# Pairwise products of 26 fields: the first packed piece of weights on other engines, tile 0's stores with one wait each, and a fourteenth tile of x ahead of them

## The chip, the core and the metric

The kernel runs on one core of one Trainium2 chip. The core has five engines that run their own instruction streams and meet at semaphores: TensorE (PE in the profile, PEld its weight loads), VectorE (DVE), ScalarE (ACT), GpSimd (POOL) and SyncE (SP), which here issues nearly all transfers. Transfers are carried out by 16 DMA engines. The metric is the device time of one execution in microseconds (us), lower is better: 242.55 us, the median of 3 runs of the kernel before (241.95 to 243.21).

## The reference: what is computed

`x` is 2048 x 26 x 32 (rows, fields, numbers per field), `W` 325 x 32 x 32 and `b` 325 x 32, one matrix and one bias for each pair of fields i < j.

```python
_I, _J = np.triu_indices(FIELD_SIZE, k=1)
v_i = x[:, i_idx, :]
v_j = x[:, j_idx, :]
t = jnp.einsum('bpd,ped->bpe', v_i, W) + b[None, :, :]
return t * v_j
```

So every row gets 325 x 32 = 10,400 output numbers, float32, 85.2 MB in all, against 9.3 MB of inputs.

## The kernel before

The 2048 rows are 16 tiles of 128 rows. `W` lies as W_stack, 128 partitions x 10,400 columns; pairs with the same first field i lie together. The fields are grouped into 11 units (`UNITS`), each at most 1024 columns, so that one unit fits one of three PSUM slots of two banks.

Precision comes from two parts of each number: a high part rounded to fp32r (a cast) and a low part, the rest (a subtraction). x is split into `x_parts` (high and low of each field side by side), turned by TensorE against an identity (`turns`, into `turned`) and copied to `x_stack` in seven half groups (`stack`). In W_stack high and low parts of a row of W stand on different partitions, so one product sums them all.

For a tile and a unit TensorE adds the bias with matmuls against `ones` (`bias`), then multiplies x_stack by the unit's columns of W_stack (`products`). VectorE multiplies the slot by x's later fields into `out_sb` (`multiply`). For two units in each tile ScalarE copies the slot to `t_sb` (`copy`) and GpSimd multiplies there; in tile 0 these are units 4 and 8, later 1 and 6. `out_sb` is two buffers, so tile t can be written only when tile t-2 is stored.

W itself comes in two ways. Units 0, 2 and 10 come as 128 rows (`load_w`), get a high part from ScalarE (`w_high`) and a low part from VectorE (`w_low`); unit 10's both come from VectorE (`w_both`). The eight others (`SPREAD`) come packed, as four pieces of 128 x 512 columns (`load_pack`): GpSimd makes a piece's high and low part (`pack_high`, `pack_low`), TensorE spreads it over the partitions with a selector (`pick`, zeros and identity columns) into a slot (`parts`), and ScalarE copies the slot to W_stack. Piece j serves two of the eight units; its high and low part lie in columns of W_stack that are filled later (units 8 and 9), so pieces 2 and 3 wait until TensorE has read pieces 0 and 1.

The order on each engine is written out by hand. SyncE's queue is: tile 0 of x, weights and pieces, x up to `RING` tiles (13 buffers), and then for each tile its stores in the order of a list (`FIRST` for tile 0, `SECOND`, `THIRD`, `STORES` later) with one more x load behind each tile's stores. Every store waits until VectorE and GpSimd have done all of their units up to the store's own (`vec_units`, `gps_units`); a store that waits holds all behind it.

Of the kernel before, what the change touches and what calls it, by code (L numbers as in the profile page):

```python
# [5 lines left out]
F, D, P, BANK = 26, 32, 128, 512  # L6
# [39 lines left out]
def pairwise_bilinear_kernel(nc: bass.Bass, x: bass.AP, W: bass.AP, W_packed: bass.AP, b: bass.AP, out: bass.AP):  # L46
# [8 lines left out]
    NU = len(UNITS)  # L55
    SLOTS, T_BANKS, RING = 3, 2, 13

# [38 lines left out]
    SECOND = [(2, 7, 12), (4, 5, 7), (4, 12, 14), (5, 4, 5), (5, 14, 15), (7, 2, 4), (9, 0, 2), (9, 15, 17), (10, 17, F - 1)]  # L96
    FIRST = [(0, 8, 9), (0, 10, 11), (1, 7, 8), (1, 11, 12), (2, 9, 10), (3, 6, 7), (3, 12, 13), (4, 5, 6), (4, 13, 14),
             (5, 4, 5), (5, 14, 15), (7, 2, 4), (7, 15, 17), (8, 1, 2), (8, 17, 18), (9, 0, 1), (10, 18, F - 1)]
    CHUNKS = [(4, 15), (0, 4), (15, F - 1)]
# [27 lines left out]
    with ctx:  # L127
# [18 lines left out]

        pick = sb("pick", [P, PARTS, 6, D], fp32r)

        b_sb = t_sb[0][:, 0:BANK]
        warm = t_sb[1][:, 0:BANK // 2].bitcast(bf16)  # L150
        slot = [ctx.enter_context(nc.psum_tensor(f"slot{s}", [P, 2 * BANK], fp32)) for s in range(SLOTS)]
        turned = [ctx.enter_context(nc.psum_tensor(f"turned{s}", [P, BANK], fp32)) for s in range(T_BANKS)]

        W_raw = out_sb[1]
# [63 lines left out]
        @block.sync  # L218
        def _(sp):
            load_x(sp, 0)  # L220
            load_w(sp, 1)
            load_pack(sp, 0)
            load_pack(sp, 1)
            load_w(sp, 2)
            load_pack(sp, 2)
            load_x(sp, 1)
            load_pack(sp, 3)
            load_w(sp, 3)
            for t in range(2, RING):
                load_x(sp, t)  # L230
            for t in range(TILES):
                for u, lo, hi in stores_of(t):
                    a, z = first_col(lo), first_col(hi)
                    sp.wait_ge(vec_done, vec_units(t, u))
                    if gps_units(t, u):
                        sp.wait_ge(gps_done, gps_units(t, u))
                    sp.dma_start(bass.AP(out.tensor, t * P * COLS + a, [[COLS, P], [1, z - a]]),
                                 out_sb[t % 2][:, a:z]).then_inc(stored[t % 2][chunk_of[lo]], 16)
                if t + RING < TILES:
                    load_x(sp, t + RING)  # L240
            for h in range(2):
                for c in range(len(CHUNKS)):
                    sp.wait_ge(stored[h][c], 16 * chunk_stores(TILES + h, c))

        @block.gpsimd
        def _(pool):
# [6 lines left out]
            for n, at in enumerate(B_AT):  # L253
# [5 lines left out]
            pool.wait_ge(ident_set, 2)  # L259
            nc.gpsimd.tensor_copy(pick[:, :, 2:4, :], ident[:, :].rearrange("p (c d) -> p c d", c=PARTS).unsqueeze(2)  # L260
                                  .to_broadcast([P, PARTS, 2, D])).then_inc(pick_set, 1)
# [43 lines left out]

            pack_high(0)
            pack_low(0)
            for j in range(1, PACKS):
# [27 lines left out]
        def _(act):  # L336
# [39 lines left out]
            w_high(0)  # L376
            w_high(1)
            stack(0, 0)
            stack(0, 1)
            parts(1)  # L380
            w_high(2)
            parts(3)
# [29 lines left out]
        def _(dve):  # L412
            nc.vector.memset(warm.bitcast(fp32), 0.0).then_inc(warm_set, 1)  # L413
            dve.wait_ge(warm_set, 1)
            for q in (0, 4):
                nc.vector.tensor_copy(pick[:, :, q:q + 2, :], warm[:, 0:2 * P].rearrange("p (c q d) -> p c q d", c=PARTS, q=2)
                                      ).then_inc(pick_zero, 1)
            dve.wait_ge(ident_set, 2)
# [58 lines left out]
            w_low(0)  # L477
            w_low(1)
            multiply(0, 0)
            w_low(2)  # L480
            x_low(1)
            x_low(2)
            multiply(0, 1)
# [5 lines left out]
            multiply(0, 6)  # L489
            multiply(0, 7)  # L490
            w_both(3)
            multiply(0, 9)
# [9 lines left out]
        def _(pe):  # L502
# [64 lines left out]
            def parts(u):  # L567

                k, n = SPREAD.index(u), USES.index(("parts", u))
                free(n)  # L570
                j = 2 * k // PARTS
                pe.wait_ge(pack_high_done, j + 1)
                for part in range(2):
                    if part:
                        pe.wait_ge(pack_low_done, j + 1)
                    for h in range(2):
                        q = (2, 0)[part]
                        done = nc.tensor.matmul(slot[n % SLOTS][:, h * BANK:(h + 1) * BANK],  # L578
                                                pick[:, (2 * k + h) % PARTS, q:q + 4, :].rearrange("p r d -> p (r d)"),
                                                pack(part, j), start=part == 0, stop=part == 1)  # L580
                done.then_inc(parts_out, 1)
# [29 lines left out]
            first(0)  # L611
            pe.wait_ge(pick_zero, 2)
            pe.wait_ge(pick_set, 1)
            parts(1)
            finish(0, 0)
            parts(3)
            first(1)
            finish(0, 1)
            first(2)
            finish(0, 2)  # L620
            turns(1)
            parts(4)
# [77 lines left out]
```

## Time and profile before

| what | value |
|---|---|
| median of 3 runs | 242.55 us (241.95 to 243.21) |
| the profiled execution, its own time | 242.95 us |
| its span, first to last instruction | 241.2 us |
| busy: PE, DVE, ACT, POOL | 198.8, 181.3, 163.2, 141.5 us |
| moved | 94.68 MB, mean 393 GB/s |
| granted TensorE clock (mean) | 0.962 |
| chain that ended last | transfers 34%, PE 31%, DVE 11%, ACT 9%, issue 6% |

Shares of busy time are over the whole span, which has three parts: about 40 us in which weights are made and tile 0 is computed, a long middle, and an end without compute. The chain is what ended last, followed back from the end. The transfer share is the mean over 16 engines; it can read a little over 1.

### The profile page before, as it was taken

How to read it: one execution, taken by the hardware profiler on the slowest of the kernel's cores; microseconds unless marked ns; L12 is line 12 of the kernel's file. 1: busy time of each engine (PE TensorE's matmuls, PEld its weight loads, DVE VectorE, ACT ScalarE, POOL GpSimd, SP SyncE). 2: the span in 40 equal slices, each digit the busy share in tenths (PEclk: the TensorE clock that was granted, in tenths of full speed). 3: DMA queues.
4: the chain of work that ended last, by engine and by line, in shares of the span. 5: the costliest groups of instructions: out<-in, count | busy, mean ns of one | idle time of the engine just before them, and what ended most of it. 6: DMA issues, size and time to landing. Idle time of an engine off the chain costs nothing.

```text
span 241.2 us, 3591 instructions
## 1 busy us (share of the span) xinstructions
PE 198.8 (82%) x1140; PEld 147.6 (61%) x1162; DVE 181.3 (75%) x358; ACT 163.2 (68%) x267; POOL 141.5 (59%) x173
## 2 busy tenths in 40 slices
PE   8769998999999999999897997979796979793000
PEld 3346776867677777777675775848485757572000
DVE  3988777889798989898887878879696968786000
ACT  7639696969696969696959494958778595930000
POOL 3734857767677676858575676766565656252000
PEclk9999999999999999999999999999999999999555
DMA  7999958999999999999999999999999999999960
GB/s 235 383 410 403 341 220 317 406 412 362 414 420 419 430 436 425 426 431 424 417 432 423 429 413 459 398 437 415 453 404 435 422 439 413 433 416 434 424 274 21
DMA packets 14562, 94.68 MB, mean 393 GB/s; under 512 B 1616, under 2 KB 2640, under 8 KB 10960
## 3 DMA queue, kind: packets, MB, share of 16 engines
q1 hardware_dynamic: 14256, 93.94, 94.4%
q10 hardware_dynamic: 288, 0.52, 0.7%
q8 instruction: 9, 0.15, 0.2%
q14 instruction: 9, 0.07, 0.1%
HBM read 9.26 MB, written 85.20 MB: 392 GB/s over the span
## 4 chain that ended last, share of the span: by engine, by line
DMA 34%; PE 31%; DVE 11%; ACT 9%; issue 6%; DVEq 0%
DMA out_dram<-out_sb 33%; PE slot L548 14%; PE slot L540 12%; DVE out_sb L455 7%; ACT x_stack L361 5%; ACT t_sb L369 3%; PE turned L533 3%; DMA t_sb<-in_L_rec_b_dram 2%; PE slot L578 2%; DVE W_stack L439 1%; DVE x_parts L427 1%; ACT W_stack L348 1%; DVE bias_rows L476 1%; DVE t_sb L474 0%; DVE t_sb L466 0%
## 5 line engine op out<-in xcount | busy, mean ns | idle before, releaser
L455 DVE TENSOR_TENSOR out_sb<-slot,x_sb 128x544 f32<-128x544 f32 (+8 forms) x336 | 166.5, 564 | 35.3 <-PE slot L548 22.8
L548 PE MATMUL slot<-W_stack,x_stack 128*128 128x512 f32 (+15 forms) x560 | 137.6, 360 | 1.2 <-DVE W_stack L439 1.2
L361 ACT ACTIVATE x_stack<-turned 64x512 fp32r<-64x512 f32 (+1 forms) x220 | 119.6, 544 | 14.4 <-PE turned L533 11.3
L540 PE MATMUL slot<-bias_rows,ones 128*128 128x512 bf16 (+1 forms) x314 | 104.8, 382 | 15.6 <-DVE out_sb L455 13.5
L300 POOL TENSOR_TENSOR out_sb<-t_sb,x_sb 128x576 f32<-128x576 f32 (+3 forms) x64 | 80.9, 1285 | 61.4 <-ACT t_sb L369 61.4
L548 PEld LDWEIGHTS slot<-W_stack,x_stack 128*128 128x128 f32 x560 | 95.0, 192 | 14.8 <-issue 1.6
L533 PE MATMUL turned<-ident_r,x_parts 128*128 128x128 f32 (+1 forms) x208 | 72.9, 395 | 2.3 <-DVE x_parts L427 1.5
L540 PEld LDWEIGHTS slot<-bias_rows,ones 128*128 128x128 bf16 x336 | 30.1, 97 | 47.1 <-DVE out_sb L455 19.6
L369 ACT ACTIVATE t_sb<-slot 128x1024 f32<-128x1024 f32 x32 | 32.8, 1026 | 31.7 <-PE slot L548 31.3
L533 PEld LDWEIGHTS turned<-ident_r,x_parts 128*128 128x128 f32 (+1 forms) x208 | 39.7, 196 | 3.5 <-DVE x_parts L427 1.4
L279 POOL TENSOR_TENSOR x_parts<-x_sb,x_parts 128x256 fp32r<-128x256 f32 (+2 forms) x45 | 34.1, 759 | 3.4
L272 POOL CAST x_parts<-x_sb 128x256 fp32r<-128x256 f32 (+2 forms) x45 | 18.3, 408 | 0.0
L348 ACT ACTIVATE W_stack<-slot 128x1024 fp32r<-128x1024 f32 x8 | 8.1, 1025 | 4.9 <-PE slot L578 4.9
L285 POOL CAST W_stack<-out_sb 128x512 fp32r<-128x512 f32 x4 | 2.8, 707 | 10.9 <-PE slot L578 7.2
L578 PE MATMUL slot<-W_stack,pick 128*128 128x512 f32 x32 | 9.1, 406 | 0.0
L508 PE MATMUL slot<-t_sb 128*128 128x512 bf16 x26 | 7.5, 451 | 1.2 <-DVE t_sb L413 1.2
L289 POOL TENSOR_TENSOR W_stack<-out_sb,W_stack 128x512 fp32r<-128x512 f32 x4 | 6.1, 1524 | 0.3
L578 PEld LDWEIGHTS slot<-W_stack,pick 128*128 128x128 f32 x32 | 5.7, 189 | 0.9
L508 PEld LDWEIGHTS slot<-t_sb 128*128 128x128 bf16 x26 | 2.8, 114 | 4.9 <-issue 2.1
L439 DVE TENSOR_TENSOR W_stack<-out_sb,W_stack 64x512 fp32r<-64x512 f32 (+1 forms) x4 | 4.3, 1101 | 0.1
L433 DVE CAST x_stack<-turned 64x512 fp32r<-64x512 f32 x4 | 2.8, 689 | 0.1
L464 DVE CAST bias_rows<-t_sb 128x512 bf16<-128x512 f32 x1 | 0.4, 428 | 2.9 <-DMA t_sb<-in_L_rec_b_dram 2.9
(23 smaller groups left out, 16.1 us busy)
## 6 DMA issues: line engine op xcount, KB each, us to landing
out_dram<-out_sb SPq DMA_DIRECT2D x12, 2816.0 KB, 19.6
out_dram<-out_sb SPq DMA_DIRECT2D x13, 1504.0 KB, 18.9
out_dram<-out_sb SPq DMA_DIRECT2D x13, 880.0 KB, 20.0
x_sb<-in_r_x_dram SPq DMA_DIRECT2D x16, 416.0 KB, 9.1
out_dram<-out_sb SPq DMA_DIRECT2D x3, 1280.0 KB, 8.5
out_dram<-out_sb SPq DMA_DIRECT2D x3, 720.0 KB, 7.3
out_dram<-out_sb SPq DMA_DIRECT2D x3, 576.0 KB, 8.1
out_dram<-out_sb SPq DMA_DIRECT2D x2, 784.0 KB, 8.2
```

Source lines behind the costliest of these rows:

```text
L272: nc.gpsimd.tensor_copy(high, src).then_inc(high_done, 1)
L279: nc.gpsimd.tensor_tensor(low, src, high.bitcast(fp32), ALU.subtract).then_inc(low_done, 1)
L300: last = nc.gpsimd.tensor_tensor(out_sb[t % 2][:, a:a + w], t_sb[n % 2][:, at:at + w], x_sb[t % RING][:, i + 1:F, :].rearrange("p f d -> p ...
L348: nc.scalar.activation(W_stack[:, unit_at[u]:unit_at[u] + unit_cols[u]], slot[USES.index(("parts", u)) % SLOTS][:, :], ACT.Copy).then_inc( ...
L361: done = nc.scalar.activation(*stack_views(t, h, k), ACT.Copy)
L369: nc.scalar.activation(t_sb[n % 2][:, 0:w], slot[use_of(t, u) % SLOTS][:, 0:w], ACT.Copy).then_inc(copied, 1)
L455: last = nc.vector.tensor_tensor(out_sb[t % 2][:, a:a + w], slot[use_of(t, u) % SLOTS][:, at:at + w], x_sb[t % RING][:, i + 1:F, :].rearra ...
L508: nc.tensor.matmul(slot[0][:, 0:BANK], warm[:, 0:P], warm, start=True, stop=True)
L533: done = nc.tensor.matmul(turned[j % T_BANKS][0:n, at:at + P], x_parts[t % 2][:, i:i + n // (2 * D), :, :] .rearrange("p f r d -> p (f r d ...
L540: nc.tensor.matmul(slot[use_of(t, u) % SLOTS][:, lo:hi], ones[:, n, :], bias_rows[:, 0:hi - lo], start=True, stop=False)
L548: done = nc.tensor.matmul(slot[use_of(t, u) % SLOTS][:, a:z], x_stack[:, place[i] * P:(place[i] + 1) * P], W_stack[:, unit_at[u] + a:unit_ ...
L578: done = nc.tensor.matmul(slot[n % SLOTS][:, h * BANK:(h + 1) * BANK], pick[:, (2 * k + h) % PARTS, q:q + 4, :].rearrange("p r d -> p (r d)"),
```

## The change

Tile 0's first packed piece is made by ScalarE (high part) and VectorE (low part); GpSimd begins with the second piece, after VectorE's last low part of x (`first_low`). VectorE does x's low parts ahead of unit 0's multiply, and TensorE turns x's second group ahead of unit 2. The stores of tile 0 wait for the one engine that wrote their columns, and `FIRST` puts the stores of units 4 and 8, GpSimd's, behind the next of VectorE's. `RING` is 14. To make room, the selector moves into the last columns of W_stack (unit 10's), so VectorE's `w_both` for these columns waits until all eight `parts` have been read.

```diff
-    SLOTS, T_BANKS, RING = 3, 2, 13
+    SLOTS, T_BANKS, RING = 3, 2, 14
...
-        pick = sb("pick", [P, PARTS, 6, D], fp32r)
+        pick = W_stack[:, unit_at[10]:unit_at[10] + (PARTS + 1) * P].rearrange("p (c r) -> p c r", r=P)
...
-                    sp.wait_ge(vec_done, vec_units(t, u))
-                    if gps_units(t, u):
+                    if t > 0 or not by_gps(t, u):
+                        sp.wait_ge(vec_done, vec_units(t, u))
+                    if t > 0 or by_gps(t, u):
                         sp.wait_ge(gps_done, gps_units(t, u))
...
-            pack_high(0)
-            pack_low(0)
+            pool.wait_ge(first_low, NP)
             for j in range(1, PACKS):
...
             w_high(1)
+            act.wait_ge(pack_in[0], 16)
+            nc.scalar.activation(pack(HIGH, 0), raw(0), ACT.Copy).then_inc(pack_high_done, 1)
             stack(0, 0)
+            w_high(2)
             stack(0, 1)
             parts(1)
-            w_high(2)
...
-            for q in (0, 4):
-                nc.vector.tensor_copy(pick[:, :, q:q + 2, :], warm[:, 0:2 * P].rearrange("p (c q d) -> p c q d", c=PARTS, q=2)
-                                      ).then_inc(pick_zero, 1)
+            nc.vector.tensor_copy(pick[:, :, 0:2 * D], warm[:, 0:2 * D].unsqueeze(1).to_broadcast([P, PARTS + 1, 2 * D])).then_inc(pick_zero, 1)
...
             w_low(1)
+            dve.wait_ge(pack_high_done, 1)
+            nc.vector.tensor_tensor(pack(LOW, 0), raw(0), pack(HIGH, 0).bitcast(fp32), ALU.subtract).then_inc(pack_low_done, 1)
+            x_low(1)
+            x_low(2)
             multiply(0, 0)
             w_low(2)
-            x_low(1)
-            x_low(2)
...
+            dve.wait_ge(parts_out, len(SPREAD))
             w_both(3)
...
-            pe.wait_ge(pick_zero, 2)
+            pe.wait_ge(pick_zero, 1)
             pe.wait_ge(pick_set, 1)
+            finish(0, 0)
             parts(1)
-            finish(0, 0)
             parts(3)
             first(1)
             finish(0, 1)
+            turns(1)
             first(2)
             finish(0, 2)
-            turns(1)
```

SyncE's queue, tile 0's stores behind unit 3, before; the last number of a row is the count of columns (640 and 384 are unit 4, 672 and 352 unit 5, 1440 and 608 units 6 and 7, 768 and 256 unit 8, 800 unit 9, 896 units 9 and 10), and behind it stand the semaphores waited for:

```order
L237 DMA out_dram<-out_sb 128x640 [waits gps_done,vec_done]
L237 DMA out_dram<-out_sb 128x384 [waits gps_done,vec_done]
L237 DMA out_dram<-out_sb 128x672 [waits gps_done,vec_done]
L237 DMA out_dram<-out_sb 128x352 [waits gps_done,vec_done]
L237 DMA out_dram<-out_sb 128x1440 [waits gps_done,vec_done]
L237 DMA out_dram<-out_sb 128x608 [waits gps_done,vec_done]
L237 DMA out_dram<-out_sb 128x768 [waits gps_done,vec_done]
L237 DMA out_dram<-out_sb 128x256 [waits gps_done,vec_done]
L237 DMA out_dram<-out_sb 128x800 [waits gps_done,vec_done]
L237 DMA out_dram<-out_sb 128x896 [waits gps_done,vec_done]
L189 DMA x_sb<-in_r_x_dram 128x832
```

and with the change:

```order
L239 DMA out_dram<-out_sb 128x672 [waits vec_done]
L239 DMA out_dram<-out_sb 128x352 [waits vec_done]
L239 DMA out_dram<-out_sb 128x640 [waits gps_done]
L239 DMA out_dram<-out_sb 128x384 [waits gps_done]
L239 DMA out_dram<-out_sb 128x1440 [waits vec_done]
L239 DMA out_dram<-out_sb 128x608 [waits vec_done]
L239 DMA out_dram<-out_sb 128x800 [waits vec_done]
L239 DMA out_dram<-out_sb 128x896 [waits vec_done]
L239 DMA out_dram<-out_sb 128x768 [waits gps_done]
L239 DMA out_dram<-out_sb 128x256 [waits gps_done]
L189 DMA x_sb<-in_r_x_dram 128x832
```

Units 4 and 8 have changed places with units 5, 9 and 10, and each store has one semaphore; the x load behind them is that of tile 13 before and of tile 14 now.

VectorE's queue from the last part of the bias to unit 1's multiply, before (L439 is the low part of weights, L427 that of x, L455 a unit's multiply):

```order
L476 CAST bias_rows<-t_sb 32x512
L439 TENSOR_TENSOR W_stack<-out_sb,W_stack 64x512 x2
L455 TENSOR_TENSOR out_sb<-slot,x_sb 128x544
L455 TENSOR_TENSOR out_sb<-slot,x_sb 128x480
L439 TENSOR_TENSOR W_stack<-out_sb,W_stack 64x512
L427 TENSOR_TENSOR x_parts<-x_sb,x_parts 128x6x32
L427 TENSOR_TENSOR x_parts<-x_sb,x_parts 128x11x32
L455 TENSOR_TENSOR out_sb<-slot,x_sb 128x576
```

and with the change (L441, L429 and L457 are the same, L482 is the first piece's low part):

```order
L478 CAST bias_rows<-t_sb 32x512
L441 TENSOR_TENSOR W_stack<-out_sb,W_stack 64x512 x2
L482 TENSOR_TENSOR W_stack<-out_sb,W_stack 128x512
L429 TENSOR_TENSOR x_parts<-x_sb,x_parts 128x6x32
L429 TENSOR_TENSOR x_parts<-x_sb,x_parts 128x11x32
L457 TENSOR_TENSOR out_sb<-slot,x_sb 128x544
L457 TENSOR_TENSOR out_sb<-slot,x_sb 128x480
L441 TENSOR_TENSOR W_stack<-out_sb,W_stack 64x512
L457 TENSOR_TENSOR out_sb<-slot,x_sb 128x576
```

The two low parts of x have moved from behind the third weight step to ahead of unit 0's multiply, with the new subtraction before them.

TensorE's queue from unit 1's bias on, before (L533 is the turning of x's second group, L578 the parts of unit 4):

```order
L540 MATMUL slot<-bias_rows,ones 128x512 x2
L548 MATMUL slot<-W_stack,x_stack 128x512
L548 MATMUL slot<-W_stack,x_stack 128x64
L548 MATMUL slot<-W_stack,x_stack 128x448
L540 MATMUL slot<-bias_rows,ones 128x512
L548 MATMUL slot<-W_stack,x_stack 128x512
L533 MATMUL turned<-ident_r,x_parts 128x128 x4
L578 MATMUL slot<-W_stack,pick 128x512 x4
```

and with the change (L539 and L584 are the same):

```order
L546 MATMUL slot<-bias_rows,ones 128x512 x2
L554 MATMUL slot<-W_stack,x_stack 128x512
L554 MATMUL slot<-W_stack,x_stack 128x64
L554 MATMUL slot<-W_stack,x_stack 128x448
L539 MATMUL turned<-ident_r,x_parts 128x128 x4
L546 MATMUL slot<-bias_rows,ones 128x512
L554 MATMUL slot<-W_stack,x_stack 128x512
L584 MATMUL slot<-W_stack 128x512 x4
```

The four turns stand ahead of unit 2's bias and product now.

## Rows read from the trace of the kernel before

**Rows 1.** Page, part 2: moved GB/s in 40 slices of 6.03 us each.

```profile
GB/s 235 383 410 403 341 220 317 406 412 362 414 420 419 430 436 425 426 431 424 417 432 423 429 413 459 398 437 415 453 404 435 422 439 413 433 416 434 424 274 21
```

**Rows 2.** Stretches at the end: length, busy us (count) by engine, clock, transfer share, GB/s.

```profile
234.00:235.00 1.00, 0.00 (x0) 0.00 (x0) 0.00 (x0) 0.00 (x0) 0.00 (x0) 0.50 0.06 24
...
239.00:240.00 1.00, 0.00 (x0) 0.00 (x0) 0.00 (x0) 0.00 (x0) 0.00 (x0) 0.50 0.07 28
```

**Rows 3.** Page, part 3: the queue q8 of instruction packets, MB, share of 16 engines.

```profile
q8 instruction: 9, 0.15, 0.2%
```

**Rows 4.** Stretches around three dips, columns as in rows 2.

```profile
27.50:27.75 0.25, 0.25 (x3) 0.21 (x2) 0.23 (x1) 0.25 (x1) 0.25 (x2) 1.00 0.11 40
27.75:28.00 0.25, 0.25 (x3) 0.20 (x2) 0.00 (x0) 0.25 (x1) 0.25 (x1) 1.00 0.34 130
...
33.25:33.50 0.25, 0.00 (x0) 0.00 (x0) 0.25 (x3) 0.25 (x1) 0.25 (x1) 1.00 0.06 23
...
34.50:35.00 0.50, 0.50 (x5) 0.36 (x3) 0.00 (x0) 0.47 (x2) 0.50 (x1) 1.00 0.06 24
35.00:35.50 0.50, 0.50 (x5) 0.39 (x5) 0.40 (x1) 0.50 (x1) 0.42 (x3) 1.00 0.00 0
35.50:36.00 0.50, 0.50 (x5) 0.35 (x3) 0.50 (x2) 0.49 (x2) 0.50 (x1) 1.00 0.08 31
...
41.25:41.50 0.25, 0.25 (x3) 0.21 (x2) 0.25 (x1) 0.00 (x0) 0.20 (x1) 1.00 0.07 27
...
41.75:42.00 0.25, 0.25 (x4) 0.17 (x4) 0.25 (x2) 0.13 (x1) 0.25 (x1) 1.00 0.88 369
```

**Rows 5.** SyncE in order of time: start us, us, queue, line, operation, tiles, count.

```profile
27.08 0.33 SPq L237 DMA_DIRECT2D out_dram<-out_sb  x1
...
35.15 0.33 SPq L237 DMA_DIRECT2D out_dram<-out_sb  x1
...
41.10 0.34 SPq L237 DMA_DIRECT2D out_dram<-out_sb  x1
```

**Rows 6.** VectorE in order of time, columns as in rows 5, idle and releaser behind.

```profile
5.29 0.69 DVE L466 TENSOR_TENSOR t_sb<-t_sb,bias_rows 64x512 f32<-64x512 f32 x1
...
6.80 0.42 DVE L472 CAST bias_rows<-t_sb 64x512 bf16<-64x512 f32 x1
7.25 0.98 DVE L474 TENSOR_TENSOR t_sb<-t_sb,bias_rows 32x512 f32<-32x512 f32 x1
8.27 1.38 DVE L476 CAST bias_rows<-t_sb 32x512 bf16<-32x512 f32 x1
9.68 2.67 DVE L439 TENSOR_TENSOR W_stack<-out_sb,W_stack 64x512 fp32r<-64x512 f32 x2
13.34 1.29 DVE L455 TENSOR_TENSOR out_sb<-slot,x_sb 128x544 f32<-128x544 f32 x2 [0.98 <-PE slot L548]
...
24.57 1.29 DVE L455 TENSOR_TENSOR out_sb<-slot,x_sb 128x672 f32<-128x672 f32 x2 [0.48 <-PE slot L548]
```

**Rows 7.** Groups by form, 4 to 33 us: shapes, count, busy us, mean ns.

```profile
L343 ACT ACTIVATE W_stack<-out_sb 128x512 fp32r<-128x512 f32 x3 | 1.8, 622 | 0.2 <-DMA out_sb<-in_L_rec_W_dram 0.2
...
L427 DVE TENSOR_TENSOR x_parts<-x_sb,x_parts 128x192 fp32r<-128x192 f32 x1 | 1.3, 1325 | 0.0
...
L427 DVE TENSOR_TENSOR x_parts<-x_sb,x_parts 128x352 fp32r<-128x352 f32 x1 | 0.5, 509 | 0.0
```

**Rows 8.** GpSimd in order of time, second and third piece, columns as in rows 5.

```profile
9.31 0.81 POOL L285 CAST W_stack<-out_sb 128x512 fp32r<-128x512 f32 x1
10.20 1.61 POOL L289 TENSOR_TENSOR W_stack<-out_sb,W_stack 128x512 fp32r<-128x512 f32 x1
...
14.99 1.60 POOL L289 TENSOR_TENSOR W_stack<-out_sb,W_stack 128x512 fp32r<-128x512 f32 x1
```

**Rows 9.** TensorE and ScalarE in order of time, columns as in rows 5.

```profile
12.50 0.80 PE L548 MATMUL slot<-W_stack,x_stack 128*128 128x512 f32 x3 [1.18 <-DVE W_stack L439]
...
18.00 0.59 ACT L361 ACTIVATE x_stack<-turned 64x512 fp32r<-64x512 f32 x1 [2.71 <-PE turned L533]
```

More of the change, by code:

```diff
@@ L96, in pairwise_bilinear_kernel @@
     SECOND = [(2, 7, 12), (4, 5, 7), (4, 12, 14), (5, 4, 5), (5, 14, 15), (7, 2, 4), (9, 0, 2), (9, 15, 17), (10, 17, F - 1)]
-    FIRST = [(0, 8, 9), (0, 10, 11), (1, 7, 8), (1, 11, 12), (2, 9, 10), (3, 6, 7), (3, 12, 13), (4, 5, 6), (4, 13, 14),
-             (5, 4, 5), (5, 14, 15), (7, 2, 4), (7, 15, 17), (8, 1, 2), (8, 17, 18), (9, 0, 1), (10, 18, F - 1)]
+    FIRST = [(0, 8, 9), (0, 10, 11), (1, 7, 8), (1, 11, 12), (2, 9, 10), (3, 6, 7), (3, 12, 13), (5, 4, 5), (5, 14, 15),
+             (4, 5, 6), (4, 13, 14), (7, 2, 4), (7, 15, 17), (9, 0, 1), (10, 18, F - 1), (8, 1, 2), (8, 17, 18)]
     CHUNKS = [(4, 15), (0, 4), (15, F - 1)]
@@ L259, in _ @@
             pool.wait_ge(ident_set, 2)
-            nc.gpsimd.tensor_copy(pick[:, :, 2:4, :], ident[:, :].rearrange("p (c d) -> p c d", c=PARTS).unsqueeze(2)
+            nc.gpsimd.tensor_copy(pick[:, 0:PARTS, 2 * D:].rearrange("p c (r d) -> p c r d", d=D), ident[:, :].rearrange("p (c d) -> p c d", c=PARTS).unsqueeze(2)
                                   .to_broadcast([P, PARTS, 2, D])).then_inc(pick_set, 1)
@@ L576, in parts @@
                     for h in range(2):
-                        q = (2, 0)[part]
+                        at = unit_at[10] + (2 * k + h) % PARTS * P + (2 * D, 0)[part]
                         done = nc.tensor.matmul(slot[n % SLOTS][:, h * BANK:(h + 1) * BANK],
-                                                pick[:, (2 * k + h) % PARTS, q:q + 4, :].rearrange("p r d -> p (r d)"),
+                                                W_stack[:, at:at + P],
                                                 pack(part, j), start=part == 0, stop=part == 1)
```

## The prediction

> **What bounds the kernel now.** I read the page's transfer slices first, then stretches of the transfer share at the end and at the dips, then the store issues, then VectorE's order of time in the first 17 us. The slices of GB/s [rows 1] show mostly 400 to 430 from 42 us on and two dips, 341 and 220, in the slices from 24.1 to 36.2 us. TensorE, VectorE and ScalarE have idle time everywhere, so the middle and the end belong to transfers, and an engine that is quicker by itself buys nothing there: only transfer time that is now unused can be won. The end says whose. From 232 us the share falls, and from 234 to 240 us it stands at 0.06 to 0.07 with 24 to 28 GB/s [rows 2], which is one of 16 transfer engines (1/16 = 0.06) working alone for 6 us. That one, the straggler, sets the end; what the other fifteen leave unused is worth nothing. A cause lies near: the page has a queue of nine packets of "instruction" kind, 0.15 MB, 0.2% of 16 engines' span [rows 3], 0.002 x 16 x 241.2 = 7.7 us. If these lie on one engine, that engine alone carries 7.7 us more; this is my inference, the rows name no engine.
>
> The Trainium skill ("Runtime: NRT & Kernel Launch", section "Instruction fetch mechanics") says that engines refill instructions in 16 KiB blocks over a DMA queue, at a cost that is mostly hidden. Nine packets of 0.15 MB fit the block size; the lone engine of [rows 2] speaks against the hiding. If fetches were hidden, no engine would lag and the result would be that of rival A below.
>
> So the question is: how much time is the straggler idle before it becomes busy for good, and how much of it goes? The share in short stretches [rows 4] shows three gaps.
> - Gap 1, 27.2 to 27.9 us: 0.11 at 27.5 to 27.75 is two engines still at work; new work comes within 27.75 to 28.0, after a store that was issued at 27.08 [rows 5].
> - Gap 2, 33.2 to 36.0: one engine (0.06) works until 35.0, then 0.00, then 0.08 in the last stretch. For the late engine the gap is 1.0 us, for the others 2.75. The store that ends it was issued at 35.15 [rows 5].
> - Gap 3, 41.1 to 41.8: 0.07 is one engine; the store of tile 1 that ends it was issued at 41.10 [rows 5].
> Gap 2 is surely the straggler's with 1.0 us if the engine that is late there is the one that is late at the end, which the fetch queue suggests. In gaps 1 and 3 it is either one of the two or one late engines (idle 0.15 and 0.2 us) or one of the others (0.8 and 0.7). Sum between 1.35 and 2.5 us; I take 0.6 + 1.0 + 0.6 = 2.2, since one or two of sixteen are late in gaps 1 and 3 and nothing says that it is the same one.
>
> **The change part by part.**
> *A fourteenth tile of x ahead of the stores.* One load of 0.426 MB at about 405 GB/s [rows 1] is 1.05 us of transfer, moved from behind tile 0's stores to before them (and so with the two that follow; the last load behind tile 2's stores is gone). It costs nothing, since every byte must move anyway. It fills gap 1 and pushes everything behind it by 1.05 us minus what it filled. By itself it is worth 1.05 us, as long as the straggler has that much idle time.
>
> *Tile 0's stores wait for one engine.* Before, the store behind 27.08 us waited for GpSimd though VectorE's columns of unit 5 were there; those of units 9 and 10 waited behind GpSimd's unit 8 until 35.15 [rows 5]. Now VectorE's stores go ahead, and unit 8's are last, with the next x load behind them. One engine's wait less is one instruction on SyncE's queue, priced at nothing: SyncE waits there.
>
> *ScalarE and VectorE make the first piece, GpSimd begins later.* Before, GpSimd worked from 6.90 on, one cast (0.81) and one subtraction (1.61) to a piece [rows 8]. While it ran, VectorE's instructions with SBUF operands took 0.98, 1.38 and 2.67 for two [rows 6], against 0.69 for the same free size at 5.29 and 0.42 for a cast at 6.80 [rows 6]. The plainest pair is the subtraction of x: 192 columns took 1.325 beside GpSimd's third piece (its subtraction ran from 14.99 to 16.59 [rows 8]), 352 took 0.509 behind it [rows 7]. The Trainium skill ("SBUF — State Buffer", section "Who interferes with whom") says that a VectorE instruction with two SBUF inputs and a GpSimd instruction that reads SBUF lock each other out whole; these rows agree. By it the lock also comes back when GpSimd starts, on the low part of weight step 2, and that price is in the sum below.
>
> VectorE then: L474 0.69 (7.25 to 7.95), L476 0.42 (8.4), two subtractions of weights at 0.69 (to 9.85; before 12.35 [rows 6]). ScalarE: the first piece's cast after its two weight casts, 0.62 [rows 7], from 7.4 to 8.0, so x_stack's first half, two of 0.59 [rows 9], ends at 9.2. Unit 0's products on TensorE begin at 9.9 instead of 12.50 [rows 9], 2.6 earlier. VectorE goes on: the piece's low part 0.69, x's low parts 0.36 (from 0.43 for 256 columns, an estimate scaled by size between 0.29 and 0.51) and 0.51 [rows 7], to 11.5. Unit 0's multiply starts there instead of 13.34 [rows 6], 1.85 earlier, and ends at 12.8. GpSimd starts at 11.5 too; its second piece is done by 11.5 + 0.8 + 1.6 = 13.9. Beside it VectorE's weight step 2 takes up to 1.33 (half of 2.67) and ends at 14.2.
>
> Unit 1 on TensorE (two bias and three product matmuls, 1.2 us, estimated from 0.80 for three products [rows 9]) runs 12.85 to 14.0, and the second group of turns, now ahead of unit 2, is out at 14.5. ScalarE's x_stack halves that wait for it start at 14.5; before they started at 18.00 after 2.71 us of idle [rows 9]. That is 3.5 earlier. The lead of what follows lies between 1.85 and 3.5. I take 3.0, nearer to the second, because that wait was the one in which ScalarE stood, and the order behind it is unchanged. GpSimd's second piece (13.9) is wanted by unit 4's parts at about 15.0 (14.5 and two matmuls of unit 2): 1.1 us to spare. If this cover goes, each further us there is an us of lead.
>
> So unit 8's stores move from 35.15 to 32.1, and tile 1's first store from 41.10 to 38.1.
>
> *The smaller edits.* The selector now lies in W_stack's last columns: one fill instead of two, a few tenths before a wait for a load; nothing. In return VectorE's last weight step waits until TensorE has done the parts of all eight units. Behind it stand units 9 and 10. On TensorE those last four matmuls follow unit 7's products at once, about 0.95 us (estimated from 0.80 for three [rows 9]), while VectorE multiplies unit 7, 1.29 us as for unit 0 [rows 6]. So the wait is hidden with 0.3 us to spare; if TensorE is held up there, the lead shrinks by what lies beyond that, at most by one such group, 0.95. I take nothing.
>
> *The sum.* The straggler needs 7.0 us for its work between gap 1 and gap 2 (28.0 to 35.0) and 5.0 to 5.6 from 36.0 to gap 3 [rows 4]. Now it gets the x load first, 1.05 us from 27.2 or 27.9, and has no gap 1 (unit 5's multiply, which began at 24.57 [rows 6], ends 3.0 earlier, near 22.9, and its stores go at once), no gap 2 (units 9, 10 and 8 by 32.1), and is through at 40.3 to 41.5. Tile 1's stores, issued at 38.1, have data moving at 38.9 (41.10 to 41.8 before). So no gap 3 either, with 1.4 to 2.6 us to spare: the whole 2.2 us is won even if the lead is only 1.5. From then on transfers are busy as before, and no compute is on the path.
>
> The profiled execution took 242.95 (span 241.2 and 1.75 around it): 242.95 - 2.2 = 240.75. It stands 0.4 above the median of 242.55, so I forecast 240.35, said as 240.4.
>
> **The rivals.**
> A. *No straggler: all sixteen engines' idle time counts.* For it: the dips are deeper in the mean, 0.7 + 2.75 + 0.7 = 4.15 us. The lead of 3.0 plus the 1.05 of x would then be won whole, 4.05: 238.9, against the median 238.5. Against it: [rows 2]; and gaps shorter for one engine by 1.8 us [rows 4].
> B. *Only the x load.* The lead is eaten, by GpSimd's late start or by the lock on weight step 2. Gap 1 is filled, gap 3 stays. 1.05 us: 241.9, against the median 241.5. For it: GpSimd's three pieces still stand ahead of its own units. Against it: 1.1 us of margin and the store order, which closes gap 2 without any lead.
> C. *Slower: VectorE does not get quicker.* If 1.38 and 1.33 are its own prices, its low parts end at 12.35 as before, and the piece (up to 1.6, as on GpSimd) and x's (1.325 + 0.51) come ahead of unit 0's multiply, which starts at 15.8 instead of 13.34. If these 2.4 us go through to tile 1, its first store is issued at 43.5 and gap 3 grows by 2.4, less 1.05 for the load: 1.35 slower, 244.3, against the median 243.9. It decides from 42.15 on (41.10 + 1.05). Against it: the pair in [rows 7].
>
> **How the numbers follow.** Forecast 0.65, A 0.13, B 0.16, C 0.06. The likeliest one's own range is 1.35 to 2.5 us won and 0.3 of scatter, 239.7 to 241.5. To hold 8 in 10, with B inside and A and C left out at the ends: 239.0 to 241.8. About 0.5%, 1.2 us, is what a measurement of this kernel can tell from no change: faster means under 241.3. Faster: 0.13 and nearly all of 0.65, 0.77; same: B and the edge of the forecast, 0.18; slower 0.05, since C stands at the edge.
>
> **What would show it.** VectorE's two weight subtractions at 0.7 each and done by 10; unit 0's products at 10; the second group of turns by 14.5; tile 1's first store near 38; a share that does not fall under 0.06 in any stretch from 3 us on, and the lone engine at the end again for some 6 us. The forecast is wrong if one engine alone still shows a gap between 27 and 42 us, if the end comes with all engines together, or if tile 1's first store leaves after 40.

## The result and the profile after

The changed kernel takes 238.60 us in the median of four runs (238.55 to 238.65), the kernel before 242.84 beside it (241.95 to 243.21): ratio 0.9837, 95% interval 0.9807 to 0.9867, 4.2 us faster. The forecast was 240.4 with a range of 239.0 to 241.8. The sign was right. The time lies outside the range, since almost twice as much was won as forecast.

The transfer slices of the changed kernel's page, to be read against [rows 1]:

```profile
GB/s 226 389 410 401 398 402 387 405 377 411 419 423 425 442 412 442 416 438 409 443 419 442 407 439 417 428 427 426 439 405 440 409 448 417 441 405 445 416 228 22
```

The two dips (341 and 220) are gone. In stretches, with the columns of [rows 2], transfers of the changed kernel now look like this where gap 2 was [rows 4], before tile 1's first store, and at the end:

```profile
33.00:34.00 1.00, 1.00 (x6) 0.58 (x4) 0.69 (x1) 0.96 (x3) 0.60 (x1) 1.00 1.05 414
34.00:35.00 1.00, 0.14 (x2) 0.10 (x2) 0.92 (x2) 1.00 (x2) 0.07 (x1) 1.00 1.02 405
...
37.00:38.00 1.00, 1.00 (x8) 0.78 (x6) 1.00 (x2) 0.00 (x0) 0.92 (x3) 1.00 0.90 352
38.00:39.00 1.00, 1.00 (x8) 0.78 (x7) 0.62 (x2) 0.72 (x1) 0.89 (x1) 1.00 0.91 372
...
230.00:231.00 1.00, 0.00 (x0) 0.00 (x0) 0.00 (x0) 0.00 (x0) 0.00 (x0) 0.50 0.09 36
231.00:232.00 1.00, 0.00 (x0) 0.00 (x0) 0.00 (x0) 0.00 (x0) 0.00 (x0) 0.50 0.06 24
...
235.00:236.00 1.00, 0.00 (x0) 0.00 (x0) 0.00 (x0) 0.00 (x0) 0.00 (x0) 0.50 0.05 21
236.00:237.00 1.00, 0.00 (x0) 0.00 (x0) 0.00 (x0) 0.00 (x0) 0.00 (x0) 0.50 0.00 0
```

No stretch of 1 us between 20 and 66 us holds less than 0.90, and at the end one engine of 16 again works alone for five to six us. So gaps 1 and 2 went and the lone engine stayed; of gap 3 a short stop is left, in which most engines stand still for 0.3 to 0.8 us before 38.4, by the packet records (they give each packet's start, length and size and name no engine; which packets belong to one engine is inferred from packets that follow on each other without a break). The compute steps, in order of time, columns as in [rows 5] with idle time and releaser behind; VectorE, GpSimd, TensorE, ScalarE, SyncE:

```profile
7.33 0.69 DVE L476 TENSOR_TENSOR t_sb<-t_sb,bias_rows 32x512 f32<-32x512 f32 x1
8.05 0.42 DVE L478 CAST bias_rows<-t_sb 32x512 bf16<-32x512 f32 x1
8.51 1.29 DVE L441 TENSOR_TENSOR W_stack<-out_sb,W_stack 64x512 fp32r<-64x512 f32 x2
9.83 0.69 DVE L482 TENSOR_TENSOR W_stack<-out_sb,W_stack 128x512 fp32r<-128x512 f32 x1
10.44 0.79 DVE L429 TENSOR_TENSOR x_parts<-x_sb,x_parts 128x192 fp32r<-128x192 f32 x2
11.14 1.29 DVE L457 TENSOR_TENSOR out_sb<-slot,x_sb 128x544 f32<-128x544 f32 x2
12.46 1.38 DVE L441 TENSOR_TENSOR W_stack<-out_sb,W_stack 64x512 fp32r<-64x512 f32 x1
...
11.99 1.30 POOL L291 TENSOR_TENSOR W_stack<-out_sb,W_stack 128x512 fp32r<-128x512 f32 x1
...
10.19 0.91 PE L554 MATMUL slot<-W_stack,x_stack 128*128 128x512 f32 x3
...
14.45 1.82 ACT L363 ACTIVATE x_stack<-turned 64x512 fp32r<-64x512 f32 x3 [0.45 <-PE turned L539]
...
31.52 1.36 SPq L239 DMA_DIRECT2D out_dram<-out_sb  x2
...
37.54 0.81 SPq L239 DMA_DIRECT2D out_dram<-out_sb  x2
```

Two weight subtractions take 1.29 where they took 2.67 beside GpSimd [rows 6]. ScalarE's stack begins at 14.45 instead of 18.00 [rows 9], unit 8's stores go at 31.52 instead of 35.15, and tile 1's first store goes at 37.54 instead of 41.10 [rows 5]: a lead of 3.56.

### The profile page after: what moved, and what is told of

Read it like the earlier page. It is cut to its first block, busy times and chain, and to the rows that moved or that the text cites. A ratio compares the mean times of both kernels' runs of the same rounds, so it can differ in the third digit from the quotient of the medians.

```text
span 236.8 us, 3604 instructions
## 1 busy us (share of the span) xinstructions
PE 199.7 (84%) x1162; PEld 148.2 (63%) x1162; DVE 178.8 (75%) x358; ACT 163.8 (69%) x268; POOL 138.7 (59%) x171
## 4 chain that ended last, share of the span: by engine, by line
PE 38%; DMA 33%; ACT 8%; DVE 7%; issue 5%; DVEq 0%
DMA out_dram<-out_sb 33%; PE slot L554 15%; PE slot L546 14%; DVE out_sb L457 7%; ACT x_stack L363 4%; PE slot L514 4%; ACT t_sb L371 3%; PE slot L584 3%; PE turned L539 3%; ACT W_stack L350 0%; DVEq L127 0%; DVE t_sb L417 0%; DVEq L456 0%
## 5 line engine op out<-in xcount | busy, mean ns | idle before, releaser
L457 DVE TENSOR_TENSOR out_sb<-slot,x_sb 128x544 f32<-128x544 f32 (+8 forms) x336 | 166.5, 564 | 33.3 <-PE slot L554 21.5
L546 PE MATMUL slot<-bias_rows,ones 128*128 128x512 bf16 x336 | 110.8, 383 | 13.2 <-DVE out_sb L457 11.4
L539 PE MATMUL turned<-ident_r,x_parts 128*128 128x128 f32 (+1 forms) x208 | 72.8, 394 | 0.5 <-ACT x_stack L363 0.5
L539 PEld LDWEIGHTS turned<-ident_r,x_parts 128*128 128x128 f32 (+1 forms) x208 | 39.8, 195 | 1.2 <-ACT x_stack L363 0.8
L514 PE MATMUL slot<-t_sb 128*128 128x512 bf16 x26 | 8.7, 506 | 1.2 <-DVE t_sb L417 1.2
L287 POOL CAST W_stack<-out_sb 128x512 fp32r<-128x512 f32 x3 | 2.3, 772 | 10.8 <-DVE x_parts L429 8.2
L584 PE MATMUL slot<-W_stack 128*128 128x512 f32 x32 | 8.6, 395 | 0.0
L584 PEld LDWEIGHTS slot<-W_stack 128*128 128x128 f32 x32 | 5.8, 189 | 0.9
L291 POOL TENSOR_TENSOR W_stack<-out_sb,W_stack 128x512 fp32r<-128x512 f32 x3 | 3.9, 1298 | 0.2
L441 DVE TENSOR_TENSOR W_stack<-out_sb,W_stack 64x512 fp32r<-64x512 f32 (+1 forms) x4 | 3.5, 901 | 0.1
```

The costliest lines, as they stand in the source:

```text
L457: last = nc.vector.tensor_tensor(out_sb[t % 2][:, a:a + w], slot[use_of(t, u) % SLOTS][:, at:at + w], x_sb[t % RING][:, i + 1:F, :].rearra ...
L514: nc.tensor.matmul(slot[0][:, 0:BANK], warm[:, 0:P], warm, start=True, stop=True)
L539: done = nc.tensor.matmul(turned[j % T_BANKS][0:n, at:at + P], x_parts[t % 2][:, i:i + n // (2 * D), :, :] .rearrange("p f r d -> p (f r d ...
L546: nc.tensor.matmul(slot[use_of(t, u) % SLOTS][:, lo:hi], ones[:, n, :], bias_rows[:, 0:hi - lo], start=True, stop=False)
```

## The experiments

Theory P is the prediction's: the lagging engine ("the straggler") had about 2.2 us of idle time in all, at most 2.5. Theory S, formed on the result: the same engine sets the end, but it lost some 4 us before tile 1, so each us of lead counts. Theory M (the mean of all engines counts) is rival A. The table has all runs. Each gain is against the kernel before as measured beside that run, and the last two columns are when the last but one and the last of the 16 engines landed its part of the very last store (1760 columns of tile 15), from the records of landings in one profiled execution:

| kernel | us | gain | last but one | last |
|---|---|---|---|---|
| before (242.84) | | | 234.67 | 240.68 |
| changed | 238.60 | 4.24 | 230.35 | 236.31 |
| load alone | 241.78 | 1.27 | 233.45 | 239.46 |
| without the load | 239.11 | 3.94 | 231.00 | 237.17 |
| piece undone | 240.77 | 2.28 | 231.43 | 237.62 |
| stores undone | 238.66 | 4.39 | 229.97 | 236.37 |
| last store of 5632 columns cut by rows | 246.80 | -3.71 | 239.52 | 244.90 |
| 11 instruction packets | 240.04 | 3.05 | 230.07 | 237.77 |
| 7 instruction packets | 237.45 | 5.60 | 229.96 | 235.31 |
| late store | 239.86 | 3.19 | 231.53 | 237.60 |
| extra late | 240.30 | 2.68 | 231.83 | 238.17 |
| extra early | 240.79 | 2.25 | 231.75 | 238.56 |
| extra ahead | 240.60 | 2.27 | 231.62 | 238.75 |

**The load alone**, on the kernel before, with the selector in its new place, which makes the room:

```diff
-    SLOTS, T_BANKS, RING = 3, 2, 13
+    SLOTS, T_BANKS, RING = 3, 2, 14
```

> The kernel before with the fourteenth buffer of x alone, and what makes room for it (the selector in W_stack's last columns, VectorE's last weight step behind the last parts); order of engines and stores as before. Theory P (the working on record: the straggler has 2.2 us of idle time in all): 1.05 us faster, 241.8 against 242.84, since the load fills idle time up to 2.2. Theory S (one transfer engine sets the end, but it has some 4 us of idle or lost time before 42 us): also 1.05, 241.8. Rival L (the load does more than its own length, because it also keeps the queue full where a store is late): 2 us or more, 240.8 or less.

It measured 241.78 (ratio 0.9943, 95% interval 0.9922 to 0.9963; later runs are given the same way), as expected by both theories. Stretches of this run, columns as before:

```profile
34.00:35.00 1.00, 1.00 (x9) 0.73 (x7) 0.27 (x3) 0.96 (x3) 1.00 (x3) 1.00 0.05 19
...
41.00:42.00 1.00, 1.00 (x8) 0.78 (x7) 0.97 (x2) 0.36 (x1) 0.92 (x2) 1.00 0.42 174
```

Gap 2 and gap 3 are still there; the load's work no longer stands behind them.

**Without the load**: the changed kernel with

```diff
-    SLOTS, T_BANKS, RING = 3, 2, 14
+    SLOTS, T_BANKS, RING = 3, 2, 13
```

> The changed kernel with 13 buffers of x, all else kept. Theory P (2.2 us of idle time, and the lead of compute alone closes all gaps): no difference, 238.6, as the lead alone takes all idle time. Theory S (some 4 us of idle or lost time, lead and load both needed): 1.05 us slower than the changed kernel, 239.6. Rival L: 2 us or more slower, 240.6.

239.11 (0.9842, 0.9819 to 0.9865) lies between the two, but what decides is the gain: the lead alone won 3.9 us, where P allows 2.5. P falls here. Lead alone and load alone add up to 5.2, together they win 4.2 to 4.4: they share about 1 us. With the lead alone the engines run dry before tile 1's first store (issued at 37.45), and the load fills part of that stretch:

```profile
37.00:38.00 1.00, 1.00 (x8) 0.78 (x7) 1.00 (x2) 0.00 (x0) 0.92 (x3) 1.00 0.10 38
38.00:39.00 1.00, 1.00 (x8) 0.80 (x8) 0.54 (x2) 0.81 (x1) 0.80 (x1) 1.00 0.82 341
```

**The piece undone**: GpSimd makes the first piece again and begins at once.

```diff
-            pool.wait_ge(first_low, NP)
-            for j in range(1, PACKS):
+            for j in range(PACKS):
...
-            act.wait_ge(pack_in[0], 16)
-            nc.scalar.activation(pack(HIGH, 0), raw(0), ACT.Copy).then_inc(pack_high_done, 1)
...
-            dve.wait_ge(pack_high_done, 1)
-            nc.vector.tensor_tensor(pack(LOW, 0), raw(0), pack(HIGH, 0).bitcast(fp32), ALU.subtract).then_inc(pack_low_done, 1)
```

> The changed kernel with GpSimd making the first packed piece again, beginning at once; ScalarE and VectorE don't make it; order of the rest, stores and load kept. GpSimd beside VectorE should stretch VectorE's four instructions from 7.3 to 9.8 us by some 2.5 us, so that the second group of turns is out near 16.6 instead of 14.4 and tile 1's first store leaves near 39.7 instead of 37.54. Theory P: no difference, 238.6, since a lead of 1.5 us was enough. Theory S: the straggler is through with tile 0 and the x load near 38.9 in the changed kernel, 0.4 us after tile 1's data could move, so 2.2 us less lead gives it 1.7 us idle: 240.3.

240.77 (0.9912, 0.9884 to 0.994). Beside GpSimd VectorE's two weight subtractions took 2.66 us again, and tile 1's first store went at 39.06, 1.52 later than in the changed kernel. The median lost 2.2 us, but the runs lie from 239.92 to 242.25, and the profiled execution, from which the 1.52 is, is the fastest of them and lost 1.3. So moving this one piece is worth between a third and a half of the change, and P, with 1.4 to 2.6 us to spare, misses again. The other 2 us of the lead come with the new order of x's low parts and turns, which no run undid by itself.

**The stores undone**: the old order in `FIRST` and both waits for each store of tile 0.

```diff
-                    if t > 0 or not by_gps(t, u):
-                        sp.wait_ge(vec_done, vec_units(t, u))
-                    if t > 0 or by_gps(t, u):
+                    sp.wait_ge(vec_done, vec_units(t, u))
+                    if gps_units(t, u):
                         sp.wait_ge(gps_done, gps_units(t, u))
```

> The changed kernel with tile 0's stores in the old order and with both waits each. Theories P and S: no difference, 238.6, since the transfers' backlog (the stores issued at 23.9 have landed only at 31.3) covers the wait for GpSimd's unit 8 at 31.5 by 3 us. Rival O (the store order is what closes gap 2): 1.0 us slower or more, 239.6.

238.66 (238.59 to 239.03): nothing. With the lead, neither the old order nor the second wait of tile 0's stores costs anything.

**The last store of 5632 columns cut by rows** (tile 15's first, two smaller ones follow it), to leave one engine out of it:

```diff
-                    sp.dma_start(bass.AP(out.tensor, t * P * COLS + a, [[COLS, P], [1, z - a]]),
-                                 out_sb[t % 2][:, a:z]).then_inc(stored[t % 2][chunk_of[lo]], 16)
+                    for r0, r1 in ([(0, 120), (120, P)] if t == TILES - 1 and lo == 4 else [(0, P)]):
+                        sp.dma_start(bass.AP(out.tensor, (t * P + r0) * COLS + a, [[COLS, r1 - r0], [1, z - a]]),
+                                     out_sb[t % 2][r0:r1, a:z]).then_inc(stored[t % 2][chunk_of[lo]], 16)
```

> The changed kernel (238.6 us) with its last store of 5632 columns cut in two by rows: 120 rows, then 8 rows. The Trainium skill's page on DMA bandwidth and descriptors says that a hardware-queue transfer is spread over the largest number of engines up to 16 that divides its rows, the lowest-numbered ones; by that the first part would go to 15 engines (8 rows each) and the second to 8 (1 row each), so that one engine would have no part in this store and the others one half row to one row more. Theory S (one transfer engine lags by the instruction packets that it carries, and the program ends with it; in the changed kernel the last of the 16 engines landed its part of the last store at 236.3 us, the one before it at 230.4): if the engine that is left out is the lagging one, the end comes near 231 to 232, so about 233.5 to 234.5 us; if the lagging one is among the eight with one row more, 239.4; if it is between, 238.6. Theory M (the program ends when the sum of all bytes is through, and the lagging engine at the end is a chance of this execution): 238.2 to 239.0, with some engine alone for about 5 us again.

246.80 (1.0141, 1.0118 to 1.0163): 3.7 us above the kernel before, and no theory had it. The two parts left 23 landings of data, 15 and 8, as the rule quoted in the expectation says. The engine that ended last can be followed through the packet records: it carried a row of the second part besides its rows of the first, so it is one of the eight, and the cut could not have relieved it. The price is another: many packets of the cut store took about twice as long. Of the 107 packets of 22.5 KB that began between 216 and 228 us, 60 took 1.2 us or more, most of these 1.6 to 1.8, where 0.84 is usual; of the 39 of 12 KB 14 took 0.7 or more instead of 0.45. In stretches of this run the engines are busy and move little:

```profile
218.00:222.00 4.00, 0.00 (x0) 0.00 (x0) 0.00 (x0) 0.00 (x0) 0.00 (x0) 0.56 0.99 246
222.00:226.00 4.00, 0.00 (x0) 0.00 (x0) 0.00 (x0) 0.00 (x0) 0.00 (x0) 0.50 0.98 239
```

Why packets slow down so was not tried.

**More and less code.** Two kernels change the number of TensorE's instructions and leave all transfers of data as they are. The first adds satisfied waits, the second leaves the bias out from tile 3 on:

```diff
+                    if t >= 4:
+                        for _ in range(8):
+                            pe.wait_ge(warm_set, 1)
```

> The changed kernel (238.6 us) with eight waits that are met at once put ahead of each of TensorE's units from tile 4 on: 528 more instructions for TensorE's sequencer, which should show as 11 instruction packets on q8 in place of 9, and the same matmuls and bytes. Theory S (the lagging engine is the one that carries these packets, about 1.05 us each by the growth of its lag): 2.1 us more, so 240.7 us, and the stretch with one engine alone at the end about 7 to 8 us in place of 5 to 6. Theory M (the mean of all engines counts): 2.1 us over 16 engines, 0.13 us, so 238.7 us and the same stretch alone. Both lean on the waits not setting the end themselves: they cost TensorE at most some 1 us in a tile, which the trace will show as idle transfer engines if it matters.

```diff
             def bias(t, u, lo, hi):
+                if t >= 3:
+                    return
...
-                                                W_stack[:, unit_at[u] + a:unit_at[u] + z], start=False, stop=z == hi)
+                                                W_stack[:, unit_at[u] + a:unit_at[u] + z], start=t >= 3, stop=t >= 3 or z == hi)
```

> The changed kernel (238.6 us) without the bias matmuls from tile 3 on (their part of the output is left out, the products start the sum): the same bytes and stores, TensorE with some 400 instructions fewer, all after the stretch in which the transfer engines still stood still, so that the transfers have work throughout as before. q8 should show 7 instruction packets in place of 9. Theory S, with the price that the run with 11 packets gave (1.4 us for two by the time, 1.7 by the lone stretch at the end): 236.9 to 237.2 us, and the last engine some 4.2 us behind the one before it at the final landing, in place of 6.0. Theory M (the mean of all engines counts): 238.5 us and 6.0 again. If a faster TensorE by itself won something, it would show as more than 2 us with the lone stretch unchanged.

The queue of instruction packets in the pages of the first and of the second:

```profile
q8 instruction: 11, 0.18, 0.3%
```

```profile
q8 instruction: 7, 0.11, 0.2%
```

Two packets more: 240.04 (0.9873, 0.9858 to 0.9887). Two fewer: 237.45 (0.9771, 0.9756 to 0.9785). By the gains of the table (3.05, 4.24 to 4.39, 5.60) a packet is worth 0.6 to 0.7 us, by the last landing 0.5 to 0.73. M expected 0.13 for two and falls. The mechanism of S is shown: the last landing moved by +1.46 and -1.00, the one before it by -0.28 and -0.39. The size that S gave for the additional packets, 1.05 each, was too high. The run without the bias has 514 instructions fewer by its page (3090 and 3604), more than the 400 expected.

**The late store**: tile 1's first store waits a little longer.

```diff
+                    if t == 1 and lo == 7:
+                        sp.wait_ge(low_done, 6)
```

> The changed kernel (238.6 us) with tile 1's first store held back until GpSimd has made the last piece of tile 2's x, which comes at 38.9 us in its trace, 1.35 us after this store goes now. Nothing else is moved. The prediction gave the lagging engine 1.4 to 2.6 us to spare at this place: by it 238.6 to 238.9 us. Theory S as read since from the landings (the lagging engine was not the late one in the gaps, and has nothing to spare here): the whole delay, 239.7 to 240.1 us, with transfer engines idle around 38 to 39.5 us.

239.86 (0.9866, 0.9847 to 0.9885). The store went at 38.95, 1.41 later, and 1.1 to 1.3 us were lost (1.29 by the last landing). Where the prediction saw 1.4 to 2.6 us to spare there are none worth naming. Stretches of this run, against those of the changed kernel above:

```profile
38.00:39.00 1.00, 1.00 (x8) 0.79 (x6) 0.58 (x2) 0.75 (x1) 0.85 (x1) 1.00 0.14 55
39.00:40.00 1.00, 1.00 (x8) 0.79 (x6) 0.76 (x1) 0.99 (x3) 0.65 (x1) 1.00 0.42 177
```

**Extra work for eight engines.** The landings of that run looked as if a lag that arises before 60 us were evened out later; this became theory E. Three kernels give eight engines, the lagging one among them, two packets of 22.5 KB more (0.84 to 0.88 us each by the packet records of the third kernel): behind tile 10's first store, behind tile 1's, and ahead of tile 1's.

```diff
+                        for k in range(2):
+                            sp.dma_start(bass.AP(out.tensor, ((TILES - 1) * P + 8 * k) * COLS + first_col(4), [[COLS, 8], [1, 5632]]),
+                                         bass.AP(x.tensor, 8 * k * 5632, [[5632, 8], [1, 5632]])).then_inc(extra, 16)
```

> The same two transfers behind tile 10's first store. Both S and E: the lagging engine has 1.7 us more in a stretch in which its lag stays, 240.1 to 240.5 us. If the engines even out late as well (theory M, the mean of all engines counts throughout): as with the early ones, 239.2 to 239.7.

240.30 (240.24 to 240.47): 1.7 us, the whole extra of one engine and not the mean of 16. That is outside what M allows, but this run says less than the two on code: the other fifteen landings moved by 1.3 us in the mean, more than the 0.8 that the extra bytes make up, and tile 13's first store went at 189.8 instead of 185.6.

> The changed kernel (238.6 us) with two more transfers behind tile 1's first store, each of 8 rows of 22.5 KB from x to a part of the output that the last tile's store writes over (nothing is left out); the same two behind tile 10's first store gave 240.3 us. They give eight engines, the lagging one among them, 2 packets more, some 1.7 us at a store packet's 0.84 us. Theory S (the lagging engine's own work and idle time set the end, early or late): 1.7 us more, 240.3, as with the late ones. Theory E (before about 60 us of the span the engines still even out, and what counts of that stretch is the time in which most of the 16 had nothing; only a lag that arises later stays): half of it, 0.85 us by the mean, 239.2 to 239.7.

240.79 (240.72 to 240.84), over both expectations. SyncE spent 2.2 us on issuing the two transfers, tile 1's second store went 2.05 later than in the changed kernel, and the first of the 16 landings moved by 1.4 as well. This run can't tell S from E.

> As in the two runs before, two transfers of 8 rows of 22.5 KB more, this time ahead of tile 1's first store, behind the load of x that stands there: the kernel's SP queue has nothing to issue between 33.8 and 37.5 us, so that no store is issued later (with the ones behind the first store, the second store went 2.05 us later, and that run can't tell the theories apart). Eight engines, the lagging one among them, have about 1.7 us more work before tile 1's first store; the other eight have nothing from about 38 us on as before, and start tile 1's store at the same time. Theory S (the lagging engine has no idle time here and its lag is kept): 1.7 us more less what it may still stand still, 240.0 to 240.5. Theory E (engines still even out here): half, 239.2 to 239.6. The prediction's own reading (1.4 to 2.6 us to spare at this place): 238.6 to 238.9.

240.60 (240.23 to 241.02): 2.0 us lost, 0.1 over S's range, with tile 1's first store issued 0.3 us earlier than in the changed kernel. At the end the first landing moved by 0.4, the middle one by 0.1 at most, the last by 2.4. The lagging engine pays at the end, almost 200 us on, for all the work that it was given before tile 1, and for 0.3 to 0.7 us that nothing here explains. E falls for this engine, and so does the prediction's reading. For the seven others with extra work the end doesn't show it in full: one of the other fifteen landings moved by 1.3 us, none of the rest by more than 0.6.

## Why the prediction was wrong in size

- **Who sets the end** held. The lone engine stayed. That the nine instruction packets lie on it was marked as an inference from [rows 2] and [rows 3]; the runs with 11 and 7 packets bear it out, since of the last two landings only its own moves with their number. The page of the Trainium skill cited there ("Runtime: NRT & Kernel Launch", section "Instruction fetch mechanics") calls the cost of fetching mostly hidden; here it is 0.6 to 0.7 us of the whole time for each block, by the gains.
- **The compute steps** held nearly one by one: weight subtractions 0.65 each and done by 9.8, unit 0's products at 10.19 (9.9 said), the multiply 11.14 (11.5), weight step 2 beside GpSimd 1.38 (up to 1.33), the stack 14.45 (14.5). Of the lead's range of 1.85 to 3.5 the value taken was 3.0; it was 3.56, just over the upper end. Of the three that were read as hidden, the store order costs nothing (stores undone), and the selector and the wait of the last weight step cost nothing that can be seen in the run with the load alone, which has both.
- **The x load** was worth 1.05 by itself in the forecast; alone it won 1.27. Beside the lead it wins 0.3 to 0.5.
- **The step that failed is the size of the straggler's idle time**: "Sum between 1.35 and 2.5 us; I take 0.6 + 1.0 + 0.6 = 2.2". The lead alone won 3.9 us and both together 4.2, so the engine that ends last had lost at least that much. With this term fell its conclusion, "the whole 2.2 us is won even if the lead is only 1.5", which had made the lead's own 0.5 us of error unimportant: 1.4 us less of lead cost 1.1 to 1.3 (the late store), 1.5 less cost 1.3 in the same execution (the piece undone). The sentence under it, that the straggler "is through at 40.3 to 41.5" and so has 1.4 to 2.6 us to spare, failed too: it was through by 38.59, as the next point shows.
- **Where the time went** can be read at tile 1's first store, in the packet records. Before, all 16 engines began it at 41.94 to 42.09 us. In the changed kernel fifteen are through with what stands ahead by 38.59 and begin it at 38.36 to 38.59; one works until 39.26. The straggler is one of the fifteen, by the late store: there all 16 began at 39.78 to 39.93, which is 1.2 to 1.6 later for the fifteen and 0.5 to 0.7 for the other, and the end came 1.29 later. So the straggler begins tile 1 3.3 to 3.7 us earlier, although the x load's 1.05 now lies ahead of it. Together that is 4.4 to 4.8 us of lost time gone, and covers the 4.37 at the last landing (240.68 to 236.31).
- **Why the term was too small** is in part open. In gap 2 the prediction seems right: the engine that carried the first instruction packet (29.87 to 30.83) is the one that worked until 35.0, so it stood still for 1.0 us. In gap 3 the engine that works until 41.71 seems to be another one, as in the changed kernel (an 8 KB packet of a second instruction queue comes shortly before that delay in both, at 37.5 and at 36.1 us); the fifteen others stood still for 0.7 to 1.2 there, against the 0.6 that was taken. In gap 1 the early engines stood still for 0.4 to 1.1, the two late ones for less, and the records don't say which the straggler was. These sum to 3.3 at most. The rest was counted as its work ("7.0 us", "5.0 to 5.6"): between 28.9 and 31.4 eight packets of 1.5 KB took 0.116 us instead of 0.065 and two of 2.7 KB 0.29 instead of 0.107, which is 0.8 us, and near 39.7 to 40.2 packets of an x load took up to 0.49 instead of 0.13. A transfer share counts a slow packet as busy, so no row of the prediction could show these. This account of the terms is a reading that no run isolates.
- **Rival A** gave 238.5 and came nearest in number, by adding up the idle time of most engines, 4.15. Its mechanism is not what happened: the mean does not count (11 and 7 packets, extra ahead). Its number is near because the straggler had lost about as much before tile 1 as the others had stood still: the last landing moved by 4.37 us, the one before it by 4.32.

## What to carry to other kernels

Where one transfer engine works alone at the end, price instruction blocks and single-engine work on that engine in full; here this held for work ahead of tile 1 as for instruction blocks of the whole run. Do not identify it by which engine is late in one gap: the late engine of gap 2 seems to have been the straggler, that of gap 3 not. Look for a place where all engines begin a transfer together, as tile 1's first store before the change; how much earlier they can begin it, plus the work moved ahead of it, is what can be won, and slow packets are in it as well as gaps. If the trace names no engine, carry the idle time of the others (4.15 us here, 4.24 won) as a case of the sum, and not only a middle of guesses. A test that delays one store by a known time tells in one run whether there is anything to spare.

Of the kernels that compute everything the changed one is the fastest, level with the one whose stores are undone. The run with 7 packets says what a shorter instruction stream of TensorE would still be worth: 1.0 to 1.4 us for 514 instructions, as far as the work left out with them has no part in it.

## What the hardware showed unexpectedly

For a cut it is not only the number of engines that counts: 60 of 107 packets of 22.5 KB took 1.2 us or more instead of 0.84 while the two parts ran.
- Issuing two transfers of 8 rows from DRAM to DRAM kept SyncE for 1.85 to 2.4 us in the three runs, against some 0.4 between two stores (37.54 and 37.97 in the changed kernel).
